# Moving routing work out of the expert windows, result stores to ScalarE's queue, and a held-back weight prefetch

**Profile.** The page is one execution under the profiler, slowest core; times in us unless marked ns, Lnnn a source line. Parts: engine busy times, 40 slices in busy tenths (PEclk is TensorE's granted clock), DMA queues, the critical chain, the costliest instruction groups (busy, mean ns, idle before and its releaser), DMA issues. The chain is left out here.

```text
span 1177.2 us, 23021 instructions
## 1 busy us (share of the span) xinstructions
PE 1056.2 (90%) x6380; PEld 915.9 (78%) x6380; DVE 793.1 (67%) x1877; ACT 599.3 (51%) x1771; POOL 572.2 (49%) x636
## 2 busy tenths in 40 slices
PE   6888967999999999999999999999999996689970
PEld 4765956888888887888888788888888885677960
DVE  2877656776767776666776677677777774566674
ACT  3004224666666665666666566666666662144430
POOL 0420024646556655646656565665666453062065
PEclk9776987999999999999999999999999998589995
DMA  9506210112111012110110210021011111599973
GB/s 281 142 1 211 71 54 10 19 29 62 20 27 56 20 28 66 19 29 20 55 28 19 66 27 20 20 55 28 19 25 22 29 19 32 162 383 343 288 210 98
DMA packets 55338, 91.71 MB, mean 78 GB/s; under 512 B 15104, under 2 KB 33536, under 8 KB 54048
## 3 DMA queue, kind: packets, MB, share of 16 engines
q1 hardware_dynamic: 50976, 80.66, 24.3%
q0 software_dynamic: 3072, 8.39, 2.3%
q10 hardware_dynamic: 1152, 1.05, 0.3%
HBM read 79.59 MB, written 18.74 MB: 84 GB/s over the span
## 5 line engine op out<-in xcount | busy, mean ns | idle before, releaser
L944 ACT ACTIVATE a_probs<-ps,a_nbias 128x128 f32<-128x128 f32 (+7 forms) x256 | 192.8, 753 | 156.1 <-DVE a_nbias L1058 154.9
L1058 DVE CUSTOM_DVE_ANT_0 ps<-ps,a_mask,a_nqrs 128x128 f32<-128x128 f32 (+7 forms) x256 | 206.6, 822 | 62.4 <-issue 38.1
L1070 DVE TENSOR_TENSOR a_pT_l<-ps,a_pT_h 128x512 fp32r<-128x512 f32 x288 | 185.0, 684 | 92.7 <-ACT a_pT_h L954 92.6
L816 POOL TENSOR_TENSOR a_qsum<-a_qrot 128x512 f32<-128x512 f32 x64 | 82.1, 1283 | 234.1 <-DVE a_qrot L708 234.1
L954 ACT ACTIVATE a_pT_h<-ps 128x512 fp32r<-128x512 f32 x288 | 159.9, 620 | 11.3 <-PE ps L1215 10.4
L1215 PE MATMUL ps<-ident,a_probs 128*128 128x128 f32 x1152 | 155.8, 275 | 4.6 <-DVE a_pT_l L1070 3.7
L1215 PEld LDWEIGHTS ps<-ident,a_probs 128*128 128x128 f32 x1152 | 130.9, 141 | 17.9 <-DVE a_pT_l L1070 7.9
L55 PE MATMUL ps<-a_kT_h,a_qT_h 128*128 128x512 f32 (+3 forms) x384 | 132.8, 346 | 13.1 <-DVE a_qT_l L1045 3.9
L56 PE MATMUL ps<-a_kT_l,a_qT_h 128*128 128x512 f32 (+3 forms) x384 | 133.9, 349 | 0.0
L57 PE MATMUL ps<-a_kT_h,a_qT_l 128*128 128x512 f32 (+3 forms) x384 | 133.7, 348 | 0.0
L55 PE MATMUL ps<-a_pT_h,a_v_h 128*128 128x512 f32 x288 | 126.2, 438 | 0.0
(11 more groups left out here) (264 smaller groups left out, 2479.2 us busy)
## 6 DMA issues: line engine op xcount, KB each, us to landing
m_w<-in_m_w SPq DMA_DIRECT2D x63, 384.0 KB, 4.9
a_recip<-recip_rows SPq DMA_DIRECT2D x64, 256.0 KB, 3.9
a_wset<-in_a_wset SPq DMA_DIRECT2D x8, 1024.0 KB, 6.2
y_rows<-in_c_zero SPq DMA_DIRECT2D x1, 8064.0 KB, 27.9
y_rows<-m_yb SPq DMA_DIRECT2D x63, 128.0 KB, 4.1
r_xT<-in_xT SPq DMA_DIRECT2D x1, 1024.0 KB
x_tok<-in_x SPq DMA_DIRECT2D x1, 1024.0 KB, 9.6
f_quant<-in_f_up_q SPq DMA_DIRECT2D x1, 1024.0 KB
```

The lines of the kernel that those rows point to most:

```text
L816: pool.tensor_tensor(qsum[:], qrot[:, 0, :], qrot[:, 1, :], ALU.add).then_inc(q_sum, 1)
L944: act.activation(probs[:, s % 2, h, 0:L], score_bank(s, h), ACT.Exp, scale=-1.0, bias=nbias[:, s % 2, h:h + 1], accum_out=total[:, s % 2, ...
L1058: dve.tensor_tensor_reduce(out=score_bank(s, hh), in0=score_bank(s, hh), in1=mask[:, S - L:S], scale=nqrs[:, s % 2, hh:hh + 1], scalar=-MA ...
L1070: dve.tensor_tensor(pT_l[:, u % FBUF, :], turn_bank(("p", s, kt)), pT_h[:, u % FBUF, :].bitcast(F32), ALU.subtract).then_inc(pT_lo, 1)
```

**Starting point.**

| what | value |
|---|---|
| median of 3 runs | 1181.48 us (1178.56 to 1186.82) |
| profiled execution | 1179.1 us, span 1177.2 us |
| busy over the span | PE 90%, VectorE 67%, ScalarE 51%, GpSimd 49% |
| expert stage begins | about 994 us |
| first gathered tile: GpSimd's issue ends, tile lands | 1029.1 us, 1034.7 us |
| SyncE's last 26 result stores | 1116.78 to 1142.8 us |
| last gather issued, last output landed | 1164.6 us, 1177.2 us |

**Computes.**

```python
logits = x @ gate_w.T + gate_b                       # 32 experts
topk_logits, topk_idx = jax.lax.top_k(logits, 4)
topk_weight = softmax(topk_logits)
xt = repeat(x, 4)[argsort(topk_idx.reshape(-1))]     # 4,096 rows, sorted by expert
gate = minimum(ragged_dot(xt, w_gate, group_sizes) + b_gate[gid], 7)
up   = clip(ragged_dot(xt, w_up, group_sizes) + b_up[gid], -7, 7)
outs = ragged_dot((up + 1) * gate * sigmoid(1.702 * gate), w_down, group_sizes) + b_down[gid]
x = layernorm(x + sum(outs[inverse order] * topk_weight, over the 4))
```

**Patch.**

- SyncE issues ten weight loads, waits until the second gathered tile has landed, and then issues the other thirteen.
- ScalarE issues the result stores, one window behind its copy; SyncE only loads weights and counts landed stores, with a lag of 6 instead of 3 windows.
- VectorE computes row numbers and the scaled softmax for all tokens before the window loop, in wide passes; picking each token's four weights and adding the down bias come after the loop. TensorE's transposes and products for that bias also come after the loop.
- The window counts that a pick needs are computed at windows 8 to 11 instead of 32 to 35.
- The last norm is done in two parts: tiles 0 to 5, scaled on ScalarE, and tiles 6 and 7, scaled on VectorE.
- At the start of the stage SyncE clears some further semaphores of the attention layer.

```diff
--- before.py
+++ after.py
...
@@ -589,6 +589,7 @@
         wset_h, wset_l = operands.wset_h, operands.wset_l
         wkv_loaded, wkv_hi, wkv_lo = operands.wkv_loaded, operands.wkv_hi, operands.wkv_lo
         wset_loaded, wset_hi, wset_lo = operands.wset_loaded, operands.wset_hi, operands.wset_lo
+        used += [operands.const_loaded, operands.table_done, wkv_loaded, wkv_hi, wkv_lo, wset_loaded, *wset_hi, *wset_lo]
...
+        PICKS = range(TOPK - 1, -1, -1)
+        NEED, EARLY, FIRST = 8, NT - 2, 10
+        wkept = sb("wkept", [P, NT, 8])
+        nshift = sb("nshift", [P, EARLY])
+        var_done, rstd_done, shift_done, scaled_act, pick_done = (sem(n) for n in (
+            "var_done", "rstd_done", "shift_done", "scaled_act", "pick_done"))
...
-        PICKS = range(TOPK - 1, -1, -1)
-        COEF_T, BASE, NEED = 18, 22, 32
...
-            sp.wait_ge(results.cleared, 16)
-            LAG = 3
+            LAG = 6
...
             sp.wait_ge(where_done, 2)
             for k in range(NW):
+                if k == FIRST:
+                    sp.wait_ge(xg_loaded[1], 16)
                 load_weights(k)
-            for k in range(WINDOWS + 2):
+            for k in range(WINDOWS):
                 if k + NW < WINDOWS:
                     sp.wait_ge(down_mm, k + 1)
                     load_weights(k + NW)
-                if k >= 2:
-                    n = k - 2
-                    sp.wait_ge(y_done, n + 1)
-                    sp.dma_start(y_rows[n * P:(n + 1) * P, :], yb[:, n % NY, :]).then_inc(y_stored[n % NY], 16)
-                    if n >= LAG:
-                        stored_in_order(n - LAG)
+                if k >= LAG:
+                    stored_in_order(k - LAG)
             for n in range(WINDOWS - LAG, WINDOWS):
                 stored_in_order(n)
...
             for t in range(NT):
-                sp.wait_ge(norm.s_x, t + 1)
+                if t < EARLY:
+                    sp.wait_ge(scaled_act, t + 1)
+                else:
+                    sp.wait_ge(norm.s_x, t - EARLY + 1)
                 sp.dma_start(out[t * P:(t + 1) * P, :], x_tok[:, t, :]).then_inc(stored, 16)
...
-                pool.wait_ge(wrow_done, NT + 1)
+                pool.wait_ge(wrow_done, 1)
...
-            norm.pool(pool)
+            pool.memset(norm.power[:], -0.5).then_inc(rstd_done, 1)
+            for first_t, end in ((0, EARLY), (EARLY, NT)):
+                pool.wait_ge(norm.s_mv, end)
+                pool.tensor_scalar(norm.var[:, first_t:end], norm.mv[:, first_t:end, 1], LN_EPS, None, ALU.add)\
+                    .then_inc(var_done, 1)
+                pool.wait_ge(rstd_done, 1)
+                pool.wait_ge(var_done, 1 if end == EARLY else 2)
+                pool.tensor_tensor(norm.rstd[:, first_t:end], norm.var[:, first_t:end], norm.power[:, first_t:end], ALU.pow)\
+                    .then_inc(rstd_done, 1)
...
+                if k == 0:
+                    act.wait_ge(results.cleared, 16)
                 act.activation(yb[:, k % NY, :], y_bank(k), ACT.Copy).then_inc(y_done, 1)
 
+            def store_result(k):
+                act.wait_ge(y_done, k + 1)
+                act.dma_start(y_rows[k * P:(k + 1) * P, :], yb[:, k % NY, :]).then_inc(y_stored[k % NY], 16)
+
             rows_transposed(0)
-            for k in range(WINDOWS + 2):
+            for k in range(WINDOWS + 3):
                 if k + 1 < TILES:
                     rows_transposed(k + 1)
                 if k < WINDOWS:
                     gelu(k)
-                if k >= 2:
+                if k >= 3:
+                    store_result(k - 3)
+                if 2 <= k < WINDOWS + 2:
                     copy_result(k - 2)
-                if COEF_T <= k < COEF_T + NHALF:
-                    th = k - COEF_T
-                    act.wait_ge(coefT_mm, th + 1)
-                    act.activation(coefT[:, th * HALF:(th + 1) * HALF], ps[0:NE, 6 + th, :], ACT.Copy)\
-                       .then_inc(coefT_done, 1)
+            for th in range(NHALF):
+                act.wait_ge(coefT_mm, th + 1)
+                act.activation(coefT[:, th * HALF:(th + 1) * HALF], ps[0:NE, 6 + th, :], ACT.Copy)\
+                   .then_inc(coefT_done, 1)
+            act.wait_ge(shift_done, 1)
+            act.wait_ge(rstd_done, 2)
+            for t in range(EARLY):
+                act.activation(x_tok[:, t, :], x_tok[:, t, :], ACT.Identity, bias=nshift[:, t:t + 1],
+                               scale=norm.rstd[:, t:t + 1]).then_inc(scaled_act, 1)
...
-            def token_rows(t):
...
-                dve.max(wkept[:, t, :], wkey[:, 1, :]).then_inc(wrow_chain, 1)
-                dve.wait_ge(wrow_chain, 6 * t + 4)
-                dve.tensor_tensor(is_pick[:], wide(wkey[:, 1, :], TOPK),
...
+            dve.wait_ge(exp_done, NT)
+            dve.tensor_tensor(expo[:], expo[:], chosen, ALU.mult).then_inc(coef_chain, 1)
+            dve.tensor_tensor(shift[:], wcum[:], wins[:], ALU.subtract).then_inc(wrow_chain, 1)
+            dve.wait_ge(wrow_chain, 1)
+            dve.scalar_tensor_tensor(out=shift[:], in0=shift[:], scalar=float(P), in1=first[:], op0=ALU.mult,
+                                     op1=ALU.subtract).then_inc(wrow_chain, 1)
+            dve.wait_ge(wrow_chain, 2)
+            dve.tensor_tensor(place[:], place[:], wide(shift[:], NT), ALU.add).then_inc(wrow_chain, 1)
+            dve.wait_ge(wrow_chain, 3)
+            dve.scalar_tensor_tensor(out=key[:], in0=place[:], scalar=1.0, in1=chosen, op0=ALU.add, op1=ALU.mult)\
+               .then_inc(wrow_chain, 1)
+            dve.wait_ge(wrow_chain, 4)
+            for t in range(NT):
+                dve.max(wkept[:, t, :], key[:, t, :]).then_inc(wrow_chain, 1)
+            dve.wait_ge(wrow_chain, 4 + NT)
+            dve.tensor_scalar(wrow[:], wkept[:, :, 0:TOPK], -1.0, None, ALU.add).then_inc(wrow_done, 1)
+            dve.tensor_reduce(most[:], wkept[:, :, 0:TOPK].rearrange("p t k -> p k t"), AX.X, ALU.max)\
+               .then_inc(most_done, 1)
+            dve.wait_ge(coef_chain, 1)
+            dve.tensor_reduce(esum[:], expo[:], AX.X, ALU.add).then_inc(coef_chain, 1)
+            dve.wait_ge(coef_chain, 2)
+            dve.reciprocal(rsum[:], esum[:]).then_inc(coef_chain, 1)
+            dve.wait_ge(coef_chain, 3)
+            dve.tensor_tensor(expo[:], expo[:], rsum[:].rearrange("p (t o) -> p t o", o=1)
+                              .broadcast_to([P, NT, NE]), ALU.mult).then_inc(coef_chain, 1)
+            dve.wait_ge(coef_chain, 4)
+
+            def pick_weights(t):
+
+                dve.tensor_tensor(is_pick[:], wide(key[:, t, :], TOPK),
                                   wkept[:, t, 0:TOPK].rearrange("p (k o) -> p k o", o=1).broadcast_to([P, TOPK, NE]),
                                   ALU.is_equal).then_inc(wrow_chain, 1)
-                dve.wait_ge(wrow_chain, 6 * t + 5)
+                dve.wait_ge(wrow_chain, 4 + NT + 2 * t + 1)
                 dve.tensor_tensor(pick[:], is_pick[:], wide(expo[:, t, :], TOPK), ALU.mult).then_inc(wrow_chain, 1)
-                dve.wait_ge(wrow_chain, 6 * t + 6)
-                dve.tensor_reduce(coef[:, t, :], pick[:], AX.X, ALU.add).then_inc(wrow_done, 1)
+                dve.wait_ge(wrow_chain, 4 + NT + 2 * t + 2)
+                dve.tensor_reduce(coef[:, t, :], pick[:], AX.X, ALU.add).then_inc(pick_done, 1)
...
-                if k == 4:
-                    dve.wait_ge(exp_done, NT)
...
-                if 8 <= k < 8 + NT:
-                    token_rows(k - 8)
-                if k == 8 + NT:
-                    dve.wait_ge(wrow_chain, 6 * NT)
-                    dve.tensor_scalar(wrow[:], wkept[:, :, 0:TOPK], -1.0, None, ALU.add).then_inc(wrow_done, 1)
-                    dve.tensor_reduce(most[:], wkept[:, :, 0:TOPK].rearrange("p t k -> p k t"), AX.X, ALU.max)\
-                       .then_inc(most_done, 1)
-                if k - BASE in range(1, 2 * (NT // 2), 2):
-                    q = (k - BASE) // 2
-                    dve.wait_ge(base_mm, q + 1)
-                    dve.wait_ge(x_stored, 16 * NT)
-                    dve.tensor_tensor(xa[:, 2 * q:2 * q + 2, :], ps[:, 6 + q % 2, :].rearrange("p (t n) -> p t n", t=2),
-                                      xa[:, 2 * q:2 * q + 2, :], ALU.add).then_inc(base_done, 1)
...
+            for t in range(NT):
+                pick_weights(t)
+            def moments(first, end):
+                dve.wait_ge(norm.s_stats, end)
+                for t in range(first, end):
+                    dve.bn_aggr(norm.mv[:, t, :], norm.stats[:, t, :]).then_inc(norm.s_mv, 1)
+
+            for q in range(NT // 2):
+                dve.wait_ge(base_mm, q + 1)
+                dve.wait_ge(x_stored, 16 * NT)
+                dve.tensor_tensor(xa[:, 2 * q:2 * q + 2, :], ps[:, q, :].rearrange("p (t n) -> p t n", t=2),
+                                  xa[:, 2 * q:2 * q + 2, :], ALU.add).then_inc(base_done, 1)
             dve.wait_ge(base_done, NT // 2)
```

(48 more changed lines are left out.)

**Outcome.** The edit saved 1.5% of the run time.

| | before | after |
|---|---|---|
| median | 1182.82 us (1178.56 to 1186.82, 4 runs) | 1164.61 us (1162.51 to 1168.29, 4 runs) |
| profiled execution | 1179.1 us, span 1177.2 us | 1168.29 us, span 1166.3 us |

The ratio is 0.985, with a 95% interval of 0.9806 to 0.9894. The kernel became 18.2 us faster on the medians, where some 8 us were forecast. The time lies inside the forecast range, but not in the case that was called the likeliest.

What follows compares the result with a forecast made beforehand. DMA engines were to hold the windows to an end near 1135 us; 30 us of VectorE work and 6 us of norm behind them gave a span near 1170 us, about 1173 us on the median, range 1162 to 1183 us.

Steps and rivals of the forecast that it cites:

- the case that was called the likeliest: Whole kernel: a time within 1% of before, chance 0.57; faster by over 1% had 0.36, slower 0.07.
- the windows end at 1135 us: Expert stage's window loop: its end comes near 1135 us instead of 1140 us, as the DMA engines keep much of TensorE's gain.
- everything behind the windows: Expert stage after the window loop: 30 us of new VectorE work, then the two-part norm ending 6 us later.
- what the windows lose: Expert windows: row numbers cost 7.7 us over eight windows, bias products some 6 us more in the next 13.
- the DMA engines as the limit: Expert windows: DMA full from 1048 to 1094 us, so about 1.9 us per window in the first 32, later 1.5 us.
- the stores: Expert windows: stores no longer hold ScalarE and SyncE back, so gathers start well before 1122 us.
- the gathers leave the critical path: End of expert stage: the 32 gathers in a row, before from 1122.52 us to 1164.6 us, no longer set the end.
- a tail of 30 us of VectorE work: Behind the windows: eight picks of 0.9 us, bias 2.7 us, 32 sums of 0.50 us, statistics 3.5 us.
- The norm behind the last statistics: End of kernel: the norm in two parts ends 6 us later instead of 9 us.
- the first tile land 3 us after the end of its gather's issue: Start of expert stage: the first tile lands in perhaps 3 us instead of 5.6 us.

**Why the prediction was right in its range and too small in its size.**

The time lies near the low end of the range, and the gain was more than twice the forecast one. In the profiles the miss is in one term. The forecast let the windows end at 1135 us, which is 107.1 us after the first row gather of the kernel before; they ended after 98.9 us. For everything behind the windows it had 36 us, and it took 36.3 us, but by chance, as is shown below.

**The main cause.** Most of the gain needs two changes together. GpSimd's chain of 32 pick gathers ends the kernel, and it can start only when the windows that the first pick needs are computed and their results are stored. Two things held that moment back side by side: VectorE's and TensorE's extra work in the windows, and SyncE, whose one program issued both the weight loads and the result stores at 1.65 us for each pair behind a burst of loads.

- With the extra work taken out, the stores still on SyncE and all 23 first loads sent at once, the kernel took 1179.6 us, ratio 0.9998. With the count of landed stores lagging by 6 instead of 3, as in the kernel after, it took 1175.1 us, ratio 0.995.
- With the stores moved to ScalarE but the work still in the windows it took 1176.1 us, ratio 0.9953.
- With both it took 1164.6 us, ratio 0.985.

From the first row gather to the first pick gather the profiles show 94.7 us before, 93.1 us and 90.6 us for the work taken out alone, 89.3 us for the stores moved alone, and 77.8 us for both. The single changes give 4.1 us (at the lag of 6) and 5.4 us, both together 16.9 us. (The kernels with the stores moved also hold back thirteen of the first 23 weight loads, which is worth about 2 us: without it the kernel with both took 1167.9 us and its first pick gather came after 79.7 us.)

**Right: what the windows lose.** The forecast took 7.7 us for the row numbers and some 6 us for the bias out of the windows, and said that TensorE alone would end its windows some 15 us earlier. From the first row gather to the end of the last down product it was 114.2 us before and 98.9 us after, 15.3 us less, of which the earlier first tile is 1.3 us. It took the moved stores too: with the work taken out but the stores on SyncE the windows ended after 112.4 us, or 109.3 us with the longer lag.

**Wrong: the DMA engines as the limit.** This step is the term that missed. A busy share of 0.98 to 1.02 at 349 GB/s was read as full, and from it 1.0 us for each weight load and 0.46 us for each small transfer were made a floor under the windows; of the 15 us TensorE would gain only 5 us were left. After, the same engines moved 401 and 403 GB/s at a share of 1.05, and no window waited for weights: a window with its load, its store and its row gather, 1.9 us by the forecast's prices, took 1.55 us. The loads did take longer, the median from issue to landing rose from 4.9 us to 14.8 us, but a load is issued 23 windows ahead, about 30 us. What the kernel before moved was what its windows and SyncE asked for. With the work out of the windows and the stores on SyncE (lag of 3) the rate stayed at 369 and 342 GB/s, with windows waiting for stores and not for weights.

The Trainium skill, "DMA: Bandwidth & Descriptors", section "Rules for kernel authors", says that DMAs issued from several engines run on the same 16 DMA engines, and that spreading them only saves the issuing sequencer's time. The runs agree that issue time was what was to be saved: SyncE's 1.66 us for each load and store together had become longer than a window. With the stores on ScalarE's queue the kernel took 1167.9 us instead of 1175.1 us, all else alike (no load held back, a lag of 6).

**Wrong by omission: the stores.** The forecast named the stores in one sentence and counted the work in the windows as a sum of its own. It did not ask whether SyncE could follow quicker windows. The trace of before had the answer: SyncE's steps of 1.65 us against windows of 1.33 us near the end of its loop, and 26 stores left to issue after its last weight load.

**Wrong: the gathers leave the critical path.** They did not. The last pick gather was issued at 1155.58 us, its rows landed 2.73 us later, and the last sum began at 1158.33 us, 0.02 us after that. It was close: VectorE's statistics before it ended at 1158.19 us. The forecast had a tail of 30 us of VectorE work behind the windows and treated it as the end. VectorE's stretch from the first pick to the last statistics is indeed 30.3 us, but with waits for gathers in it: a sum takes 0.40 us in a run, not 0.50 us, and the eight picks took 6.8 us, not 7.2 us. The norm behind the last statistics took 7.0 us, not 6 us. The agreement of the total is chance.

**Given back: one gather of 8.40 us.** The moved picks and bias adds put VectorE's sums later behind the first gathers, so that more of them run without a break beside the gathers: 25 sums, where it was 18 before. The timeline of after:

```profile
1138.22 3.26 DVE L1739 SCALAR_TENSOR_TENSOR x_tok<-m_yg,m_coef,m_xa 128x256 f32<-128x256 f32 x8
1139.17 1.14 POOL L1492 DMA_INDIRECT m_yg<-y_rows,m_wrow  x1 [0.30 <-issue]
1140.62 8.40 POOL L1492 DMA_INDIRECT m_yg<-y_rows,m_wrow  x1 [0.30 <-issue]
1141.39 6.81 DVE L1739 SCALAR_TENSOR_TENSOR x_tok<-m_yg,m_coef,x_tok 128x256 f32<-128x256 f32 x17
1148.24 0.43 DVE L74 BATCH_NORM_STATS2 mn_stats<-x_tok 128x6 f32<-128x256 f32 x1
1149.33 0.95 POOL L1492 DMA_INDIRECT m_yg<-y_rows,m_wrow  x1 [0.30 <-issue]
```

The gather begins among the last of the first eight sums and ends 0.35 us after the statistics step behind the run. Before, ten sums followed the first eight, and the gather took 3.66 us. With the sums held back until all gathers had landed, no gather took more than 1.03 us, and the 32 were issued in 39.3 us instead of 46.7 us. So about 7 us of gather time go to VectorE's sums; the kernel with the sums held back took 1174.2 us all the same, as the sums then stood at the end.

The Trainium skill, "SBUF — State Buffer", section "SBUF: two separate sides", describes a port pair that VectorE and GpSimd share, under an exclusive lock held for a whole instruction, and says that GpSimd cannot write the descriptors of its DMAs while VectorE runs an operation in a two-port mode. The trace agrees that a GpSimd gather stops beside VectorE's work. It differs in the length: a sum is one instruction of 0.48 us, and the gather was held across 17 of them. The runs show that the sums hold it, and not by which port or in which mode.

**The hold on the weight loads.** The forecast had the first tile land 3 us after the end of its gather's issue instead of 5.6 us. The 5.6 us, and the 1034.7 us in the table of the profile before, belong to the second tile. The timeline of before:

```profile
1027.87 1.22 POOL L1480 DMA_INDIRECT x_tok<-x_rows,m_ids  x1 [25.83 <-DVE m_ids L1629]
1029.38 0.95 POOL L1480 DMA_INDIRECT x_tok<-x_rows,m_ids  x1 [0.30 <-issue]
...
1033.28 0.69 PE L1774 MATMUL ps<-ident,x_tok 128*128 128x128 f32 x2 [6.54 <-DMA x_tok<-x_rows,m_ids]
...
1034.70 0.69 PE L1774 MATMUL ps<-ident,x_tok 128*128 128x128 f32 x2 [0.73 <-DMA x_tok<-x_rows,m_ids]
```

TensorE transposed the first tile at 1033.28 us, 4.2 us after the issue ended; in the kernel after it was 2.8 us, so the gain was 1.4 us and not 2.6 us. From the start of that gather the transpose came after 4.1 us with the hold, 5.9 us without it and 5.4 us in the kernel before. With the hold taken out alone the kernel took 1167.9 us. The hold is a side matter; with the stores on SyncE behind it, it even did harm (1185.6 us against 1179.6 us without it).

**What to carry to other kernels.**

Count for every engine that paces a loop, the DMA-issuing ones too, what one step costs it: removing the slowest piece of work gains little when the next pace, here one load and one store on one queue, is nearly as slow. A DMA busy share near 1 is no proof of a limit; look whether the consumers wait for data and whether the time to landing grows. When indirect gathers end the chain, look whether a long unbroken run of VectorE's sums holds one of them back; moving all sums behind the gathers was no cure here, as the kernel then took 1174.2 us.

**What the runs showed of the hardware.**

- The DMA engines showed a busy share of 1.02 at 376 GB/s and of 1.05 at 401 GB/s: the share hardly tells the two apart.
- A gather issued by GpSimd was held for 8.40 us beside a run of 17 VectorE sums, 4.84 us with the work back in the windows, and took 1.03 us at most without sums beside it.
- The logit products ran at a granted clock of 0.50, the lower of TensorE's two levels (1.2 GHz), in some executions, and of 0.69 in others as the mean of the 9 us around them, and took 6.0 us or 3.7 us; a comparison that starts ahead of them carries these 2.3 us.
